# Scattering the experts' result rows to a place per token and choice, and collecting them with plain transfers

## The chip, the cores and the metric

The kernel runs on one core of a Trainium2 chip. The metric is the device time of one execution in microseconds (us). The kernel before took 2235.35 us, the median of three runs (2234.48 to 2235.82).

## What is computed

The reference runs four stages over N = 1250 tokens (nodes) of width D = 512: a graph attention, a mixture of experts, a message passing network and a spline network. The change touches the second alone. Cut to what matters:

```python
router_probs = softmax(x @ router_w.T)            # 64 experts
topk_p, topk_i = top_k(router_probs, 6)           # 6 choices per token
topk_p = topk_p / sum(topk_p)
# each expert takes the tokens that chose it, up to C = 234 of them
hg, hu = expert_in @ w_gate.T, expert_in @ w_up.T
expert_out = (silu(hg) * hu) @ w_down.T
sparse = segment_sum(gate * expert_out, token)    # a token's 6 rows are summed
out = shared_out + sparse
```

## The kernel before, in words

`attention` is followed by `feed_forward`, which is a layer norm, `routing` and `experts`. At the end of `experts` stands a second block that this text calls the collecting stage. Each block ends in a barrier of all engines.

**Attention.** While its scores run, POOL clears half of the DRAM tensor `yrows` (L624), 16 MB, from a tile of zeros.

**Routing.** DVE finds for each token and choice k the slot (a row of a table of 128 places times 128 columns, two columns per expert) and writes it to `c.kidx`. It fills `entry` (token number and gate, L1016 and L1018), and POOL scatters the entries to the DRAM table `slots` in 60 indirect DMAs (L873). A token's 125-row batches (B = 125, NB = 10) are also stored as rows in DRAM (`nrows`, L847), ten stores by SP from four buffers.

**Experts.** Each of the 64 experts takes one pass of 128 rows, or two when more than 128 tokens chose it: 91 passes here, 27 experts with two and 37 with one. The number of passes comes from a table, and each engine loops with a register count (`Passage`). In a pass PE runs 12 matmuls of gate and up (L1196), 6 matmuls of the down projection of the pass before (L1208) and two transposes of `he` (L1226). After an expert's last pass it turns the token rows of the expert two further on (`turn`, L1183, 8 transposes). ACT does the silu (L1273), the high parts of x (L1275), copies the down result out of PSUM to `y` (L1278), copies the turned `he` to `hh` (L1281), and rounds the next experts' weights to their high part (L1241, L1247). DVE makes the low parts of the weights (L1301 `wgl`, L1308 `wdl`; two operands in SBUF each), `he` (L1332), `xl` (L1314) and `hl` (L1339). POOL gathers the token rows of expert e + 2 by two indirect DMAs once turn e is done (L1157). SP loads the weights, 1.5 MB per expert, and stores each `y` (256 KB, L1133) to a column of `yrows`, so that a row's place there is its slot. `y` has two buffers for each parity of the expert, one per pass; ACT waits before an expert's first pass for the stores of the expert two before (`s_st`). The last down result goes through `ylast` (L1286, L1147).

**Collecting.** For each of the ten batches POOL gathers six times 125 rows of `yrows` by the slots in `kidx` (L1357), into one of PS = 4 buffers. PE adds the six and turns them in one go: 24 matmuls against the identity into one PSUM bank (L1369). DVE adds the bank to `xT` (L1379). Then the next block's layer norm begins with PE's L285.

Of the kernel before, what the change touches and what calls it, by code (L numbers as in the profile page):

```python
# [21 lines left out]
P = 128  # L22
N = 1250
# [28 lines left out]
DUMP = P * CH  # L52

# [278 lines left out]
def attention(c, d):  # L332

    nc = c.nc
    with ExitStack() as ctx:
# [280 lines left out]
        with nc.Block() as block:  # L616
            @block.gpsimd
            def _(pool):
# [4 lines left out]
                second = d["yrows"][0:DUMP, :].rearrange("(p e h) f -> p e h f", p=P, h=2)[:, :, 1, :]  # L623
                pool.dma_start(second, nought[:, :].rearrange("p (o n) -> p o n", o=1).broadcast_to([P, NE, D]))\  # L624
# [175 lines left out]
def routing(c, d, wexp, s_rgu, s_rdn, ahead):  # L800

    nc = c.nc
    with ExitStack() as ctx:
# [21 lines left out]
        entry = sb("entry", [B, NB, TOPK, 2], F32)  # L825
        ecol = sb("ecol", [B, NB, NE], F32)
        tok = sb("tok", [B, NB], F32)
        before = sb("before", [B, B], F16)
        ones16 = sb("ones16", [B, B], F16)
        zero = sb("zero", [1, D], F32)  # L830
        blank = sb("blank", [P, CH + 1, 2], F32)
# [6 lines left out]
        with nc.Block() as block:  # L838
            @block.sync
            def _(sp):  # L840
# [3 lines left out]
                sp.dma_start(d["yrows"][DUMP:DUMP + 1, :], zero[0:1, 0:D]).then_inc(s_init, 16)  # L844
# [8 lines left out]
                sp.wait_ge(s_init, 32)  # L853

            @block.gpsimd
            def _(pool):
                pool.memset(zero[:, :], 0.0)
                pool.memset(blank[:, :, 0], float(N))
                pool.memset(blank[:, :, 1], 0.0).then_inc(s_zero, 1)
# [4 lines left out]
                pool.iota(tok[:, :], pattern=[[B, NB]], base=0, channel_multiplier=1,  # L864
# [4 lines left out]
                pool.wait_ge(s_init, 32)  # L869
# [91 lines left out]
            def _(dve):  # L961
# [109 lines left out]
def experts(c, d, wexp, s_rgu, s_rdn):  # L1071

    nc = c.nc
    with ExitStack() as ctx:
        sb = lambda name, shape, dt: ctx.enter_context(nc.sbuf_tensor(name, shape, dt))
        table = sb("table", [CH, P, 2], F32)
        idx = sb("idx", [CH, P], U32)
        gates = sb("gates", [CH, P], F32)
# [7 lines left out]
        y = sb("y", [CH, 2, 2, D], F32)  # L1086
        ylast = sb("ylast", [CH, D], F32)
        s_tab, s_idx, s_blank, s_t, s_xh, s_xl, s_gu, s_sg, s_he, s_th, s_hh, s_hl, s_dn, s_y, s_ghi, s_glo, s_dhi, \
            s_dlo, s_end = (c.sem("ex_" + n) for n in (
                "tab", "idx", "blank", "t", "xh", "xl", "gu", "sg", "he", "th", "hh", "hl", "dn", "y", "ghi", "glo",  # L1090
                "dhi", "dlo", "end"))
        s_g = [c.sem(f"ex_g{i}") for i in range(2)]
        s_st = [c.sem(f"ex_st{i}") for i in range(2)]
        ydst = d["yrows"][0:DUMP, :].rearrange("(p e) f -> p e f", p=CH)
# [11 lines left out]
        with nc.Block() as block:  # L1106
            @block.sync
            def _(sp):
                sp.dma_start(table[:, :, :], d["slots"][0:DUMP, :].rearrange("(p e) t -> p e t", p=CH))\
                    .then_inc(s_tab, 16)  # L1110
                pas = Passage(c, sp, "sp")
                pas.total("spn")
                col = sp.alloc_register("ycol")
                sp.reg_mov(col, 1)
# [4 lines left out]
                for e in range(-1, NE):  # L1119
                    if e + 1 + WR < NE:  # L1120
                        sp.wait_ge(s_glo, e + 2)
                        load(e + 1 + WR, GU, s_rgu)
                        sp.wait_ge(s_dlo, e + 2)
                        load(e + 1 + WR, DN, s_rdn)
                    if e < 0:
                        continue
                    if e == 1:
                        sp.wait_ge(s_st[0], 16)
                    n = pas.sum("spn", e, 2 * e)
                    with sp.Fori(0, pas.count(e)) as k:  # L1130
                        sp.wait_ge(s_y, n + k + 2)
                        to = sp.snap(col, min_val=0, max_val=P - 1)
                        sp.dma_start(ydst[:, bass.ds(to, 1), :], y[:, e % 2, bass.ds(k, 1), :])\  # L1133
                            .then_inc(s_st[e % 2], 16)
                        sp.reg_mov(col, sp.to_reg(k + 2 * e))
                    pas.add("spn", e)
                    pas.fetch(e + 1)
# [14 lines left out]
            def _(pool):  # L1152
# [1004 lines left out]
```

## Time and profile before

| what | us |
|---|---|
| median of three runs | 2235.35 |
| the profiled execution's own time | 2243.05 |
| its span, first to last instruction | 2241.3 |
| experts, 609 to 1126 | 517 |
| collecting, 1126 to 1226 | 100 |

The profiled execution took 1.7 us more than its span, and 7.7 us (0.34%) more than the median. The mean granted clock of TensorE was 0.951 of full speed. Times in the rows are from the start of the span; "idle" in brackets is the time for which the engine stood before that instruction, with what ended it. PE is TensorE's matmuls, PEld its weight loads, POOL is GpSimd, SP the engine that issues most transfers. For an indirect DMA the duration shown is the time on POOL, not that of the data.

### The profile page before, as it was taken

Reading aid. Unit: us, or ns where it says so; the run is one execution under the profiler, and the core shown is the slowest. Engines: PE = TensorE matmul, PEld = TensorE weight load, DVE = VectorE, ACT = ScalarE, POOL = GpSimd, SP = SyncE. Lnnn points to the kernel's source line nnn. Section 1 sums busy time; section 2 is a strip of 40 time slices with the busy share of each in tenths; the row PEclk is TensorE's granted clock in tenths of the full one; section 3 lists DMA queues with packets and bytes.
Section 4 is the critical chain, followed back from the end, with each engine's and each line's share of the span. In section 5 each row is a group of like instructions: output and inputs, shape, how many; then the busy total and the mean of one; then the engine's idle time right before and its main releaser. Section 6 shows DMA issues by size and latency. Waiting matters only on the chain. (4 is left out here: it accounts for less than half of the span.)

```text
span 2241.3 us, 35000 instructions
## 1 busy us (share of the span) xinstructions
PE 1940.6 (87%) x10201; PEld 1481.8 (66%) x10201; DVE 1346.8 (60%) x1861; ACT 1100.6 (49%) x1719; POOL 645.2 (29%) x468
## 2 busy tenths in 40 slices
PE   4875997979889999999967769999899984899998
PEld 2554443445467777777755358888668854798997
DVE  6783788154257667777601535555433349999996
ACT  2663664221157667667600146666322226767664
POOL 3001100007644334444275067777200005000000
PEclk8998998979989999999989889999999997999999
DMA  2202931113168769787555167777301140000001
GB/s 85 80 14 53 364 91 51 35 55 103 13 228 306 272 224 331 283 304 281 180 151 175 40 159 188 193 194 186 86 28 34 38 167 2 1 1 1 1 1 47
DMA packets 121605, 282.66 MB, mean 126 GB/s; under 512 B 51616, under 2 KB 58778, under 8 KB 111966
## 3 DMA queue, kind: packets, MB, share of 16 engines
q1 hardware_dynamic: 53646, 189.25, 24.7%
q0 software_dynamic: 67792, 91.34, 14.4%
q8 instruction: 85, 1.39, 0.3%
q14 instruction: 82, 0.67, 0.1%
HBM read 242.05 MB, written 53.89 MB: 132 GB/s over the span
## 5 line engine op out<-in xcount | busy, mean ns | idle before, releaser
L2070 PE MATMUL ps<-ft,kw 128*128 128x157 f32 x2304 | 327.6, 301 | 38.6 <-DVE ft L1994 24.4
L2070 PEld LDWEIGHTS ps<-ft,kw 128*128 128x128 f32 x2304 | 314.3, 191 | 52.7 <-DVE ft L1994 31.5
L1157 POOL DMA_INDIRECT xg<-nrows,idx x128 | 211.4, 1651 | 271.4 <-PE ps L1183 242.0
L1475 POOL DMA_INDIRECT pg<-prows,srcI x170 | 209.9, 1234 | 79.0 <-issue 46.2
L1506 PE MATMUL ps<-ehot,msg 125*128 125x125 f32 x1360 | 164.4, 280 | 17.2 <-ACT ehot L1598 11.4
L1506 PEld LDWEIGHTS ps<-ehot,msg 125*128 125x128 f32 x1360 | 158.9, 195 | 30.4 <-issue 19.2
L1196 PE MATMUL ps<-wh,xh 128*128 128x512 f32 x364 | 151.6, 416 | 6.3 <-DVE xl L1314 4.5
L2018 ACT ACTIVATE ksq<-ksrc,kn 128x942 f32<-128x942 f32 (+2 forms) x120 | 110.1, 920 | 94.5 <-DVE cube L1977 94.3
L1301 DVE TENSOR_TENSOR wgl<-wexp,wh 128x2048 fp32r<-128x2048 f32 x64 | 146.6, 2290 | 0.3 <-issue 0.3
L1241 ACT ACTIVATE wh<-wexp 128x2048 fp32r<-128x2048 f32 x64 | 122.6, 1917 | 44.3 <-PEq L838 44.3
L1196 PE MATMUL ps<-wgl,xh 128*128 128x512 f32 x364 | 143.2, 393 | 0.0
L1196 PE MATMUL ps<-wh,xl 128*128 128x512 f32 x364 | 142.8, 392 | 0.0
L1937 POOL COPY ksrc<-nT 128x628 f32<-128x628 f32 x8 | 10.5, 1308 | 453.9 <-SPq L1929 250.9
L1584 ACT ACTIVATE msg<-epre 125x1024 f32<-125x1024 f32 x85 | 89.3, 1054 | 69.7 <-DVE epre L1538 56.8
L1977 DVE SCALAR_TENSOR_TENSOR cube<-ksrc,kn,ksq 128x942 f32<-128x942 f32 (+2 forms) x120 | 119.5, 1010 | 1.7 <-ACT ksq L2018 0.9
L1548 DVE TENSOR_TENSOR ST<-ST,ps 128x500 f32 x43 | 29.1, 676 | 137.2 <-PE ps L1506 61.1
L1538 DVE TENSOR_TENSOR epre<-ps,pg 125x1024 f32<-125x1024 f32 x85 | 101.3, 1219 | 13.7 <-DMA pg<-prows,srcI 8.6
L1332 DVE SCALAR_TENSOR_TENSOR he<-esg,gates,ps 128x256 f32<-128x256 f32 x91 | 43.4, 477 | 92.5 <-ACT esg L1273 89.2
L1183 PE MATMUL ps<-ident,xg 128*128 128x128 f32 x512 | 71.5, 285 | 30.3 <-DMA xg<-nrows,idx 29.5
L1369 PE MATMUL ps<-ident,part 125*128 125x125 f32 x480 | 69.4, 293 | 31.1 <-DMA part<-yrows,kidx 29.1
L1273 ACT ACTIVATE esg<-ps 128x256 f32<-128x256 f32 x91 | 35.0, 384 | 112.6 <-PE ps L1196 112.5
L873 POOL DMA_INDIRECT slots<-entry,kidx x60 | 71.6, 1194 | 55.9 <-issue 55.9
(298 smaller groups left out, 4265.5 us busy)
## 6 DMA issues: line engine op xcount, KB each, us to landing
wexp<-wexp_d SPq DMA_DIRECT2D x64, 1024.0 KB
wexp<-wexp_d SPq DMA_DIRECT2D x64, 512.0 KB
yrows<-y SPq DMA_DIRECT2D x91, 256.0 KB
yrows<-nought POOLq DMA_DIRECT2D x1, 16384.0 KB, 57.2
attr<-attr_d SPq DMA_DIRECT2D x42, 250.0 KB
kw<-kw_d SPq DMA_DIRECT2D x2, 4608.0 KB
qs<-qk SPq DMA_DIRECT2D x32, 156.2 KB, 6.8
ks<-qk SPq DMA_DIRECT2D x32, 156.2 KB, 7.2
```

What stands on the lines that cost most here:

```text
L873: pool.indirect_dma_start(d["slots"], bass.IndirectOffsetOnAxis(ap=c.kidx[:, b, k:k + 1], axis=0), entry[:, b, k, :], None, bounds_check=D ...
L1157: pool.indirect_dma_start(xg[:, e % 2, h, :], None, d["nrows"], bass.IndirectOffsetOnAxis(ap=idx[:, 2 * e + h:2 * e + h + 1], axis=0), bou ...
L1196: mm = pe.matmul(c.psf[:, GATE:GATE + 2 * FE], lhs[:, k, :], rhs, start=(k == 0 and i == 0), stop=(k == KD - 1 and i == 2))
L1241: act.activation(wh[:, s, GU], wexp[:, r, GU], ACT.Copy).then_inc(s_ghi, 1)
L1301: dve.tensor_tensor(gl[:, e % WG, :], wexp[:, r, GU], wh[:, s, GU].bitcast(F32), ALU.subtract)\
L1475: pool.indirect_dma_start(pg[:, p % 4, t % 2, :], None, d["prows"], bass.IndirectOffsetOnAxis(ap=c.srcI[:, t:t + 1], axis=0)).then_inc(s_g ...
L1506: mm = pe.matmul(c.ps[:, ACC, m * W:m * W + W], msg[:, u % 2, q, m * P:m * P + P], hot[:, q, :], start=(q == 0), stop=(q == last))
L1538: dve.tensor_tensor(pre[:, p % 3, :, :], c.ps[0:B, at:at + 2, :], pg[:, p % 4, :, :], ALU.add)\
L1584: act.activation(msg[:, u % 2, q:q + 2, :], pre[:, p % 3, :, :], ACT.Relu).then_inc(s_msg, 1)
L1977: dve.scalar_tensor_tensor(cube[:, j % RT, cs], x, kcol(NEG, j), sq[:, j % 2, cs], ALU.add, ALU.mult).then_inc(s_cube, 1)
L2018: act.activation(sq[:, j % 2, cs], x, ACT.Square, bias=kcol(NEG, j)).then_inc(s_sq, 1)
L2070: mm = pe.matmul(c.ps[:, bank + m // 2, m % 2 * CB:m % 2 * CB + CB], w[:, k, f, m * P:m * P + P], ft[:, f % RF, a:a + CB], start=False, st ...
```

## The change

`yrows` now has one row per token and choice, 7500 rows rounded up to 7552, where before it had one per slot. POOL clears all of it in attention. Each entry of `slots` carries a third word, the row's home: 6 * token + choice; empty slots carry 7500, which is out of bounds and so is skipped. In `experts` the stores move from SP to POOL: for each pass POOL waits until the last scatter of this parity has landed (`s_st`), copies the column of homes to `pick`, waits for it and for `y`, and issues an indirect DMA that scatters the rows of `y`. `y` has one buffer per parity instead of two, and ACT now waits for `s_st` before each pass's copy to `y`; it also copies `hh` ahead of `y`. POOL gathers expert e + 3 ahead of the scatters of expert e, on the same condition as before (turn e + 1 done). SP only loads weights. In the collecting stage SP issues ten plain transfers of 125 partitions by 12 KB from `yrows`, one per batch, into PS = 6 buffers; DVE adds the upper three rows of each token to the lower three, and PE sums and turns the remaining three with 12 matmuls.

```diff
-                second = d["yrows"][0:DUMP, :].rearrange("(p e h) f -> p e h f", p=P, h=2)[:, :, 1, :]
-                pool.dma_start(second, nought[:, :].rearrange("p (o n) -> p o n", o=1).broadcast_to([P, NE, D]))\
+                pool.dma_start(d["yrows"].rearrange("(p r) f -> p r f", p=P),
+                               nought[:, :].rearrange("p (o n) -> p o n", o=1).broadcast_to([P, YR // P, D]))\
                     .then_inc(s_rows, 16)
...
+                pool.iota(entry[:, :, :, 2], pattern=[[B * TOPK, NB], [1, TOPK]], base=0, channel_multiplier=TOPK,
                           allow_small_or_imprecise_dtypes=True)
...
-                        dve.scalar_tensor_tensor(junk[:, b, k, :], key[:, b, :], k8[:, b, k:k + 1], gate[:, b, :],
-                                                 ALU.is_equal, ALU.mult, accum_out=entry[:, b, k, 1:2])
-                        ins = dve.tensor_copy(entry[:, b, k, 0:1], tok[:, b:b + 1])
+                        ins = dve.scalar_tensor_tensor(junk[:, b, k, :], key[:, b, :], k8[:, b, k:k + 1], gate[:, b, :],
+                                                       ALU.is_equal, ALU.mult, accum_out=entry[:, b, k, 1:2])
...
-        y = sb("y", [CH, 2, 2, D], F32)
+        y = sb("y", [CH, 2, D], F32)
...
+                for e in range(WR, NE):
+                    sp.wait_ge(s_glo, e - WR + 1)
+                    load(e, GU, s_rgu)
+                    sp.wait_ge(s_dlo, e - WR + 1)
+                    load(e, DN, s_rdn)
...
+                pool.wait_ge(s_idx, 3)
+                for q in range(2):
+                    pool.dma_start(d["spare"][q * P:q * P + P, :], c.one[:, :]).then_inc(s_st[q], 16)
...
+                def scatter(q, source, n, free):
+                    column = bass.ds(pool.snap(col, min_val=0, max_val=P), 1)
+                    picked, there = pool.snap(n + 1), pool.snap(n + 2)
+                    pool.wait_ge(s_st[q], free)
+                    pool.sem_inc(s_mark, 1)
+                    pool.tensor_copy(pick[:, q:q + 1], home[:, column]).then_inc(s_pick, 1)
+                    pool.wait_ge(s_pick, picked)
+                    pool.wait_ge(s_y, there)
+                    pool.sem_inc(s_mark, 1)
+                    pool.indirect_dma_start(
+                        d["yrows"], bass.IndirectOffsetOnAxis(ap=pick[:, q:q + 1], axis=0), source, None,
+                        bounds_check=N * TOPK - 1, oob_is_err=False).then_inc(s_st[q], 16)
+
+                pool.wait_ge(s_t, 1)
+                gather(2)
                 for e in range(NE):
-                    pool.wait_ge(s_t, e + 1)
-                    if e + 2 < NE:
-                        gather(e + 2)
+                    q = e % 2
+                    if e + 3 < NE:
+                        pool.wait_ge(s_t, e + 2)
+                        gather(e + 3)
+                    n, m = pas.sum("pooln", e, 2 * e), pas.sum(f"pool{q}", e // 2, e // 2 * 2)
+                    with pool.Fori(0, pas.count(e)) as k:
+                        scatter(q, y[:, q, :], n + k, pool.snap((m + k + 1) * 16))
+                        pool.reg_mov(col, pool.to_reg(k + 2 * e))
...
-                    if e >= 2:
-                        act.wait_ge(s_st[q], pas.sum(f"act{q}", e // 2, e // 2 * 2) * 16)
...
-                        act.wait_ge(s_dn, n + k + 1)
-                        act.activation(y[:, q, bass.ds(k, 1), :].rearrange("p o f -> p (o f)"), c.ps[:, DOWN, :],
-                                       ACT.Copy).then_inc(s_y, 1)
+                        down_done, free = act.snap(n + k + 1), act.snap((m + k + 1) * 16)
                         act.wait_ge(s_th, n + k + 1)
                         act.activation(hh[:, :, :].rearrange("p k n -> p (k n)"), c.psf[:, TURN:TURN + 2 * CH], ACT.Copy)\
                             .then_inc(s_hh, 1)
+                        act.wait_ge(s_dn, down_done)
+                        act.wait_ge(s_st[q], free)
+                        act.activation(y[:, q, :], c.ps[:, DOWN, :], ACT.Copy).then_inc(s_y, 1)
...
-    PS = 4
+    PS = 6
...
+            @block.sync
+            def _(sp):
                 for b in range(NB):
                     if b >= PS:
-                        pool.wait_ge(s_sum, b - PS + 1)
-                    for k in range(TOPK):
-                        pool.indirect_dma_start(
-                            part[:, b % PS, k, :], None, d["yrows"],
-                            bass.IndirectOffsetOnAxis(ap=c.kidx[:, b, k:k + 1], axis=0)).then_inc(s_p[b % PS][k], 16)
+                        sp.wait_ge(s_sum, b - PS + 1)
+                    sp.dma_start(part[:, b % PS, :, :],
+                                 d["yrows"][b * B * TOPK:(b + 1) * B * TOPK, :].rearrange("(p k) f -> p k f", p=B))\
+                        .then_inc(s_p[b % PS], 16)
...
+                def half(b):
+
+                    dve.wait_ge(s_p[b % PS], 16 * (b // PS + 1))
+                    near, far = part[:, b % PS, 0:TOPK // 2, :], part[:, b % PS, TOPK // 2:, :]
+                    dve.tensor_tensor(near, near, far, ALU.add).then_inc(s_half, 1)
```

## Rows read from the trace of the kernel before

**Rows 1.** Busy time by stretch: experts and collecting; engines, granted clock, DMA share, GB/s.
```profile
core 0: us, PE busy (x) PEld busy (x) DVE busy (x) ACT busy (x) POOL busy (x), PEclk, DMA share, GB/s
609.00:1126.00 517.00, 477.29 (x2338) 378.09 (x2338) 356.22 (x498) 342.55 (x586) 213.12 (x129) 0.98 0.75 263
1126.00:1226.00 100.00, 69.62 (x481) 60.40 (x482) 6.76 (x10) 0.00 (x0) 72.22 (x60) 0.93 0.58 155
```

**Rows 2.** Groups of instructions by line, collecting stage: busy us, mean ns, idle before.
```profile
L1357 POOL DMA_INDIRECT part<-yrows,kidx x60 | 72.2, 1204 | 52.1 <-ACTq L1350 34.1 <-issue 18.0
L1369 PEld LDWEIGHTS ps<-ident,part 125*128 125x128 f32 x480 | 60.2, 198 | 40.5 <-DMA part<-yrows,kidx 35.5 <-issue 3.9 <-DVE xT L1379 1.0
L1379 DVE TENSOR_TENSOR xT<-xT,ps 128x500 f32<-128x500 f32 x10 | 6.8, 676 | 96.1 <-PE ps L1369 96.1
```

**Rows 3.** Timeline around the collecting stage: its first and last instructions.
```profile
1122.90 0.60 ACT L1286 ACTIVATE ylast<-ps 128x512 f32<-128x512 f32 x1 [2.21 <-PE ps L1208]
1124.38 0.34 SPq L1147 DMA_DIRECT2D yrows<-ylast  x1
1127.64 1.23 POOL L1357 DMA_INDIRECT part<-yrows,kidx  x1 [34.15 <-ACTq L1350]
...
1133.59 6.64 PE L1369 MATMUL ps<-ident,part 125*128 125x125 f32 x34 [10.73 <-DMA part<-yrows,kidx]
...
1223.36 0.67 DVE L1379 TENSOR_TENSOR xT<-xT,ps 128x500 f32<-128x500 f32 x1 [8.17 <-PE ps L1369]
...
1225.79 1.52 PE L285 MATMUL ps<-xT,meanw 128*128 128x512 f32 x3 [2.46 <-PEq L100]
```

**Rows 4.** Busy time by stretch: nrows stores (125 rows), first loads (dstI, 125 rows), experts with one pass.
```profile
493.00:501.00 8.00, 6.67 (x66) 6.50 (x66) 2.54 (x9) 0.67 (x2) 0.00 (x0) 0.50 0.34 130
2.00:2.40 0.40, 0.00 (x0) 0.00 (x0) 0.00 (x0) 0.00 (x0) 0.23 (x1) 1.00 0.31 90
842.00:856.00 14.00, 13.12 (x68) 10.51 (x67) 12.40 (x14) 11.35 (x16) 8.11 (x5) 1.00 1.01 355
```

**Rows 5.** Waits in the experts stage: who waited for what, us in total, times, longest.
```profile
POOL xg L1157 <- PE ps L1183: 242.0, 59, 9.3
PE ps L1183 <- DMA xg<-nrows,idx: 29.5, 15, 13.6
```

**Rows 6.** Timeline of one two-pass expert: POOL, DVE, ACT and PE.
```profile
795.91 2.65 POOL L1157 DMA_INDIRECT xg<-nrows,idx  x1 [6.32 <-PE ps L1183]
798.87 1.00 POOL L1157 DMA_INDIRECT xg<-nrows,idx  x1 [0.30 <-issue]
...
795.39 2.29 DVE L1301 TENSOR_TENSOR wgl<-wexp,wh 128x2048 fp32r<-128x2048 f32 x1
797.60 1.22 DVE L1308 TENSOR_TENSOR wdl<-wexp,wh 128x1024 fp32r<-128x1024 f32 x1
...
804.42 0.60 ACT L1278 ACTIVATE y<-ps 128x512 f32 x1 [0.53 <-PE ps L1208]
804.91 0.38 ACT L1281 ACTIVATE hh<-ps 128x256 fp32r<-128x256 f32 x1
805.18 1.06 ACT L1247 ACTIVATE wh<-wexp 128x1024 fp32r<-128x1024 f32 x1
806.13 1.92 ACT L1241 ACTIVATE wh<-wexp 128x2048 fp32r<-128x2048 f32 x1
...
804.11 0.38 PE L1226 MATMUL ps<-ident,he 128*128 128x128 f32 x2
```

**Rows 7.** Scatters to slots in routing: group by line.
```profile
L873 POOL DMA_INDIRECT slots<-entry,kidx x59 | 70.5, 1194 | 55.5 <-issue 55.5
```

**Rows 8.** Timeline: a gather, the turn that used it, and POOL after the next turn.
```profile
837.09 2.64 POOL L1157 DMA_INDIRECT xg<-nrows,idx  x1 [6.34 <-PE ps L1183]
840.03 1.00 POOL L1157 DMA_INDIRECT xg<-nrows,idx  x1 [0.30 <-issue]
...
846.56 1.09 PE L1183 MATMUL ps<-ident,xg 128*128 128x128 f32 x8 [0.40 <-DMA xg<-nrows,idx]
```

**Rows 9.** DMA issues: size and us from issue to landing.
```profile
yrows<-ylast SPq DMA_DIRECT2D x1, 256.0 KB, 2.0
```

**Rows 10.** Busy time by stretch: the clock before and after PE's idle time at 1124.
```profile
1124.00:1134.00 10.00, 0.41 (x2) 0.41 (x3) 0.00 (x0) 0.00 (x0) 5.14 (x5) 0.57 0.31 86
1134.00:1144.00 10.00, 9.07 (x57) 8.69 (x56) 0.68 (x1) 0.00 (x0) 8.12 (x7) 0.75 0.64 170
```

More of the change, by code:

```diff
@@ L52 @@
 DUMP = P * CH
+YR = -(-N * TOPK // P) * P
 _WIDTHS = [("bq", 2), ("bk", 2), ("ba", KD), ("bf", KD), ("b2", KD), ("bih", 12), ("bhh", 12), ("gamma", KD),
@@ L1075, in experts @@
         sb = lambda name, shape, dt: ctx.enter_context(nc.sbuf_tensor(name, shape, dt))
-        table = sb("table", [CH, P, 2], F32)
+        table = sb("table", [CH, P, 3], F32)
         idx = sb("idx", [CH, P], U32)
+        home = sb("home", [CH, P + 1], U32)
+        pick = sb("pick", [CH, 2], U32)
         gates = sb("gates", [CH, P], F32)
@@ L1085, in experts @@
         hh, hl = (sb("h" + n, [P, 2, CH], F32R) for n in "hl")
-        y = sb("y", [CH, 2, 2, D], F32)
+        y = sb("y", [CH, 2, D], F32)
         ylast = sb("ylast", [CH, D], F32)
         s_tab, s_idx, s_blank, s_t, s_xh, s_xl, s_gu, s_sg, s_he, s_th, s_hh, s_hl, s_dn, s_y, s_ghi, s_glo, s_dhi, \
-            s_dlo, s_end = (c.sem("ex_" + n) for n in (
+            s_dlo, s_pick, s_mark = (c.sem("ex_" + n) for n in (
                 "tab", "idx", "blank", "t", "xh", "xl", "gu", "sg", "he", "th", "hh", "hl", "dn", "y", "ghi", "glo",
-                "dhi", "dlo", "end"))
+                "dhi", "dlo", "pick", "mark"))
         s_g = [c.sem(f"ex_g{i}") for i in range(2)]
         s_st = [c.sem(f"ex_st{i}") for i in range(2)]
-        ydst = d["yrows"][0:DUMP, :].rearrange("(p e) f -> p e f", p=CH)
         GU, DN = slice(0, WGU), slice(WGU, WEXP)
@@ L1171, in _ @@
+                ends = [pool.snap((pas.sum(f"pool{q}", NE // 2, NE) + 1) * 16) for q in range(2)]
+                last = pool.snap(ends[0] + 16)
+                scatter(0, ylast[:, :], pas.sum("pooln", NE, 2 * NE), ends[0])
+                pool.wait_ge(s_st[1], ends[1])
+                pool.wait_ge(s_st[0], last)
             @block.tensor
@@ L1295, in _ @@
                 dve.tensor_copy(gates[:, :], table[:, :, 1]).then_inc(s_idx, 1)
+                dve.memset(home[:, P:], N * TOPK)
+                dve.tensor_copy(home[:, 0:P], table[:, :, 2]).then_inc(s_idx, 1)
                 def weights(e):
@@ L1365, in _ @@
                         pe.wait_ge(s_x, b - 1)
-                    for k in range(TOPK):
-                        pe.wait_ge(s_p[b % PS][k], 16 * (b // PS + 1))
+                    pe.wait_ge(s_half, b + 1)
+                    for k in range(TOPK // 2):
                         for m in range(KD):
                             mm = pe.matmul(c.ps[:, b % 2, m * B:m * B + B], part[:, b % PS, k, m * P:m * P + P],
-                                           c.ident[0:B, 0:B], start=(k == 0 and m == 0), stop=(k == TOPK - 1),
+                                           c.ident[0:B, 0:B], start=(k == 0 and m == 0), stop=(k == TOPK // 2 - 1),
                                            skip_group_check=True)
@@ L2149 @@
     d["out"] = nc.dram_tensor("out_d", (P, KD, N), F32, kind="ExternalOutput").ap()
-    for name, shape in (("slots", ((CH + 1) * P, 2)), ("nrows", (N, D)), ("yrows", (DUMP + 1, D)), ("prows", (N, D)),
+    for name, shape in (("slots", ((CH + 1) * P, 3)), ("nrows", (N, D)), ("yrows", (YR, D)), ("spare", (2 * P, 1)), ("prows", (N, D)),
                         ("qk", (2, 2, HV, N))):
```

71 lines of the change are left out of this document (22 added, 49 removed).

## The prediction

> **What bounds the kernel now.** I read the busy time by stretch first. In the experts stage PE is busy for 477 of 517 us, and no other engine for more than 356 (its own weight loads aside) [rows 1]: PE sets the pace, and every wait that it gets lengthens the stage. In the collecting stage PE is busy for 70 of 100 us. The groups by line say why: 60 gathers of 1.204 us on POOL with 0.30 us between them (18.0 us over 59 gaps) make 60 * 1.504 = 90 us, and PE's weight loads stood idle for the gathered rows, 35.5 us in 42 waits [rows 2]. So POOL's issuing bounds that stage. From the first gather at 1127.64 to PE's first matmul of the next block at 1225.79 lie 98.15 us [rows 3]; this is what the change goes for. The waits in the experts stage show POOL idle for 242 us on PE's turns [rows 5], the room into which the scatters are put.
>
> **Collecting stage, after.** What it removes: the 60 gathers, half of PE's matmuls. What it adds: ten transfers of 1.536 MB and a DVE addition per batch. Each transfer has 125 rows on the chip's side. The row to read is that of the nrows stores, also 125 rows and also issued by SP, up to four of them under way: the 16 DMA engines are busy for 0.34 of the time and move 130 GB/s [rows 4]. That is 5 engines of 16, working without a gap. A load of 125 rows shows 0.31 at 90 GB/s, where the rows are short (680 bytes); in the experts stage, with 128-row weights, the share is 1.01 and the rate 355 GB/s. So I take 130 GB/s: 1.536 MB / 130 GB/s = 11.8 us for each, 118 us for ten, since they all queue on the same engines. In front stands the landing time of one transfer, 2.0 us [rows 9]. Behind the last stand its half sum on DVE, 1536 columns at the 2290 ns per 2048 of L1301 [rows 6] = 1.7 us, 12 matmuls at the 198 ns of PEld plus one pipeline = 2.7 us, the addition to xT 0.7 us [rows 2], and from its end at 1224.03 to 1225.79 the barrier, 1.8 us [rows 3]. Sum 2.0 + 118.2 + 1.7 + 2.7 + 0.7 + 1.8 = 127.1 us, so **+29 us** against 98.15. All other DVE and PE work (1.7 + 0.7 and 2.4 us a batch) hides behind the 11.8 us transfers; at 355 GB/s it would hide behind 4.3 us too. Bounds: 5 engines at the 355/16 GB/s of one give 111 GB/s, +49 us; all 16 at 355 GB/s give 43.3 us for the data and 52.2 in all, -46 us.
>
> The Trainium skill, "DMA: Bandwidth & Descriptors", section "Bandwidth", has the rule that transfers of 1 MiB and more reach 75% of peak and more. By it the change would gain some 46 us here; the nrows row speaks against it for 125 rows, and I go by the row.
>
> **Experts stage: the scatter's round trip.** A two-pass expert now uses one buffer y twice. Take the one whose lead-in is in rows 6. The preceding expert's y is ready at about 795.6, when DVE's wgl has begun (795.39). The gather that POOL starts at 795.91 takes 2.65 us where the next takes 1.00: it ends 0.26 us before DVE's wdl does (798.82), so indirect DMAs do not get on while DVE subtracts weights. The scatter stands in the gather's place and ends at 798.56. Two gathers follow, 0.30 + 1.00 + 0.30 + 1.00, to 801.16. The copy to pick, its semaphores and the loop's registers are not in this trace: between the 0.30 us of a gap and about 1.0 us; I take 0.5. The scatter of the first y costs the 1.19 us of a scatter to slots [rows 7] and is issued by 802.85. It has to land before ACT may write the second y. The nearest row for an indirect DMA of 250 KB is the first one of the collecting stage: issued by 1128.87 on idle DMA engines, used at 1133.59, 4.7 us [rows 3]. That gives 807.57. With hh copied first (he is turned by 804.5), ACT could write the second y at 804.8, and hl, wgl and the lock come 0.35 us earlier, so the wait is 807.2 - 804.8 = 2.4 us. ACT has 2.9 us of weight rounding behind it [rows 6] and was just in time for the next silu, and PE waits for that, so the delay reaches PE in full: 27 * 2.4 = **+65 us**. Bounds: with the 2.0 us of a store that SP issues [rows 9] there is no wait, 0 us; with 5.5 us (a gather issued by 841.03 and used at 846.56 under full DMA load, rows 8) and 1.0 us for the registers the wait is 3.7 us, +100 us.
>
> The Trainium skill, "DMA: Bandwidth & Descriptors", section "Anatomy of one DMA", gives 2.0 us plus bytes / 436 GB/s for a DMA that POOL issues, 2.6 us here. By that estimate the wait is 0.3 us, +8 us in all; the gather's 4.7 us is measured in this trace, and I keep it.
>
> **Experts stage: gathers.** The scatter of the last pass stands before the gathers, so these end about 1.3 us later. In a run of one-pass experts a gather's data came 5.5 us after issue and PE was already waiting 0.4 us [rows 8], so there each turn is late by up to 1.3 us, shared by two experts: 0.65 * 37 = 24 us at most. Against it, longer two-pass experts relieve the DMA engines, part of the 29.5 us that PE waits for gathers [rows 5] less the 13.6 us at the start goes, and a scatter skips the empty rows (7500 written, where 91 * 128 = 11,648 were). I take **+8 us**, bounds -15 and +40.
>
> **Small parts.** Last store: SP issued it at 1124.38, 2.0 us to landing; POOL's takes from 1123.6 1.19 + 4.7 us, to 1129.5 instead of 1126.4, **+3 us**. Clock: after 10 us in which PE did little the granted clock is 0.57 there and 0.75 in the next 10 us [rows 10]; PE will be busy for 2.4 of 12 us in the collecting stage, so the next block begins at the low level: **+2 us**, 0 to 5. Routing: POOL's iota and memset come in its idle time before the first scatter to slots, the 60 removed copies of L1018 save nothing because POOL's 60 * 1.5 us is the longer, and PE ends that stage. At the start of experts, DVE's copy to home (0.3 us) and POOL's two spare transfers lie under the 13.6 us for which PE waits for the first gather [rows 5]. Without that cover they cost 0.3 and about 3 us. Clearing yrows moves 15.5 MB where it moved 16, beside attention: 0. SP's weight loads already left when DVE was done: 0.
>
> **Sum:** 29 + 65 + 8 + 3 + 2 = +107 us. The profiled execution took 2243.05, 7.7 us more than the median, so 2350 us on its scale and 2342 on that of the median.
>
> **Rivals.** (1) *The scatter lands in time*: 2.0 to 3 us. For it: the landing time of the stores; against it: every indirect DMA in the trace takes 4.7 us or more. Then 29 + 8 + 3 + 2 and up to 8 us: 2280 us. (2) *The other side, all 16 engines carry the collecting transfers, and the scatter lands in time*: place, the ten transfers; price, -46 instead of +29; it decides from about 200 GB/s on, where ten take 77 us, the stage is 12 us shorter than now, and the other +13 are just paid. For it only that these are loads with 12 KB per row, not stores of 2 KB; against it the 0.31 of the first loads. With -46 + 8 + 3: 2200 us. (3) *16 engines, but the scatter's wait stays*: -46 + 65 + 8 + 3 = 2265 us. (4) *POOL becomes the bound*: in one-pass experts it has 5.5 us for pick, a scatter and two gathers, 0.5 + 1.5 + 2.6 = 4.6 us, of which DVE's 3.4 us of subtractions block starts. If one more instruction per expert falls into that time, each of the 64 experts waits another 1 us or so, and the scatter's wait goes to its upper bound, 35 us more: 107 + 35 + 64, 2441 us. (5) The change doesn't do what it says: nothing in the code speaks for it.
>
> **Numbers.** Forecast 0.56 (own range 2300 to 2385), (1) 0.19, (2) 0.09, (3) 0.07, (4) 0.08, rest 0.01. The range 2255 to 2390 takes in the forecast with its bounds, (1) and (3). A measurement of this kernel can tell 0.2% (4.5 us) from no change. Faster 0.10, the same 0.02, slower 0.88.
>
> **What would show it.** In the profile after: DMA share near 0.33 through the collecting stage and PE waiting there for DMA at every batch, 115 us or more from the first transfer; ACT's copy to y waiting for a DMA in 27 passes by 2 to 3 us, and PE's share in the experts stage down; POOL busy for over 300 us in it. The forecast is wrong if the share in the collecting stage is near 1, or if ACT never waits for the scatter.

## The result and the profile after

| | before | after |
|---|---|---|
| median of four runs, us | 2234.91 (2234.27 to 2235.82) | 2319.80 (2307.45 to 2325.63) |
| profiled execution, us | 2243.05 | 2325.63 |
| its span, us | 2241.3 | 2323.8 |
| mean granted clock | 0.951 | 0.924 |
| experts stage, us | 518.7 | 579.5 |
| collecting stage, us | 98.1 | 126.8 |
| all behind it, us | 1015.6 | 1011.2 |

The ratio is 1.037, with a 95% interval of 1.035 to 1.040: slower by 85 us, where 107 were forecast. Here and below the experts stage runs from POOL's memset of xg to the first collecting issue, the collecting stage from there to the first weight transfer (`w<-w_d`) of the next block. These times come from one profiled execution each, and they scatter: in the seven profiles of kernels whose experts code is that of the changed kernel the experts stage takes 572 to 586 us, and the stretch behind collecting, the same code in all kernels here, takes 1005 to 1027.

The same stretches as [rows 1], after, and the middle of the collecting stage by itself (engines, granted clock, DMA share, GB/s):

```profile
core 0: us, PE busy (x) PEld busy (x) DVE busy (x) ACT busy (x) POOL busy (x), PEclk, DMA share, GB/s
609.00:1185.00 576.00, 494.43 (x2338) 392.47 (x2338) 358.65 (x497) 339.77 (x585) 328.72 (x314) 0.94 0.64 221
1185.00:1313.00 128.00, 50.62 (x241) 48.60 (x242) 23.54 (x20) 0.00 (x0) 0.00 (x0) 0.63 0.29 120
1188.00:1308.00 120.00, 47.95 (x230) 46.25 (x231) 22.86 (x19) 0.00 (x0) 0.00 (x0) 0.63 0.30 128
```

The collecting stage moves 128 GB/s with a DMA share of 0.30, as the nrows stores did [rows 4]: 0.30 of 16 engines is the work of 5. In the experts stage PE has the same 2338 records as before but is busy for 17 us longer (494.43 against 477.29), and its idle time has grown by 42 us, from 40 to 82. The timeline of the last two batches in the collecting stage shows what each waits for:

```profile
1291.62 1.76 DVE L1388 TENSOR_TENSOR part<-part 125x1536 f32<-125x1536 f32 x1 [9.15 <-DMA part<-yrows]
1302.98 1.76 DVE L1388 TENSOR_TENSOR part<-part 125x1536 f32<-125x1536 f32 x1 [9.01 <-DMA part<-yrows]
...
1304.89 5.45 PE L1377 MATMUL ps<-ident,part 125*128 125x125 f32 x24 [6.91 <-DVE part L1388]
1310.38 0.67 DVE L1396 TENSOR_TENSOR xT<-xT,ps 128x500 f32<-128x500 f32 x1 [5.05 <-PE ps L1377]
1312.62 0.36 SPq L280 DMA_DIRECT2D w<-w_d  x1
```

11.36 us lie between two batches, of which DVE waits 9 for the transfer. PE's 24 records (the trace shows two for each of the 12 matmuls) take 5.45 us at a granted clock of 0.58.

In the experts stage, the groups of instructions by line, POOL's and the first matmuls (busy us, mean ns, idle before):

```profile
L1203 PE MATMUL ps<-wh,xh 128*128 128x512 f32 x364 | 157.8, 434 | 6.7 <-DVE xl L1323 4.2 <-issue 2.5
L1127 POOL DMA_INDIRECT xg<-nrows,idx x128 | 150.8, 1178 | 58.9 <-issue 49.7 <-PE ps L1190 7.5 <-DVE home L1304 1.8
L1203 PE MATMUL ps<-wh,xl 128*128 128x512 f32 x364 | 148.5, 408 | 0.0
L1203 PE MATMUL ps<-wgl,xh 128*128 128x512 f32 x364 | 148.2, 407 | 0.0
L1154 POOL DMA_INDIRECT yrows<-y,pick x91 | 121.4, 1335 | 122.3 <-ACT y L1289 54.0 <-POOL pick L1150 48.6 <-issue 19.7
L1150 POOL COPY pick<-home 128x1 uint32 x92 | 54.4, 591 | 61.3 <-DMA yrows<-y,pick 60.7 <-issue 0.3
```

The same matmuls before, at line L1196:

```profile
L1196 PE MATMUL ps<-wh,xh 128*128 128x512 f32 x364 | 151.6, 416 | 6.3 <-DVE xl L1314 4.5 <-issue 1.8
L1196 PE MATMUL ps<-wgl,xh 128*128 128x512 f32 x364 | 143.2, 393 | 0.0
L1196 PE MATMUL ps<-wh,xl 128*128 128x512 f32 x364 | 142.8, 392 | 0.0
```

Their differences, 6.2 + 5.0 + 5.7 us, come to the 17 us: no new work, but work at a lower clock, 0.94 where it was 0.98. POOL no longer waits for PE's turns (242.0 us before [rows 5], 3.7 us now). It waits for its scatters to land (60.7 us), for y (54.0 us) and for its own steps: the copy of a 128x1 column is held up (591 ns on average where the median is 203), and in 50 passes the scatter starts 0.97 us after the copy's end (48.6 us). The waits from 623 us on (us in total, times, longest), first before, then after:

```profile
PE ps L1183 <- DMA xg<-nrows,idx: 15.9, 14, 3.5
```

```profile
POOL pick L1150 <- DMA yrows<-y,pick: 60.7, 27, 4.0
POOL yrows L1154 <- POOL pick L1150: 48.6, 50, 1.0
PE ps L1190 <- DMA xg<-nrows,idx: 38.9, 13, 6.2
ACT y L1289 <- DMA yrows<-y,pick: 23.6, 18, 2.4
PE ps L1233 <- DVE he L1341: 17.8, 17, 1.8
POOL xg L1127 <- PE ps L1190: 3.7, 2, 2.7
```

PE waits 38.9 us for gathered rows where it waited 15.9, and 17.8 us for he where before PE has no such wait. 23 + 18 and the 17 us of the clock make 58 of the 61 us by which the stage has grown. ACT waits for a scatter before it copies y in 18 passes, 1.3 us each on average; PE's own wait for y is no more than 1.1 us in all. One late gather, POOL and then DVE, ACT and PE:

```profile
865.87 1.05 POOL L1154 DMA_INDIRECT yrows<-y,pick  x1 [0.97 <-POOL pick L1150]
867.43 1.02 POOL L1127 DMA_INDIRECT xg<-nrows,idx  x1 [0.51 <-issue]
868.75 2.25 POOL L1127 DMA_INDIRECT xg<-nrows,idx  x1 [0.30 <-issue]
871.01 0.30 POOL L1150 COPY pick<-home 128x1 uint32 x1
872.28 1.05 POOL L1154 DMA_INDIRECT yrows<-y,pick  x1 [0.97 <-POOL pick L1150]
...
867.84 2.29 DVE L1310 TENSOR_TENSOR wgl<-wexp,wh 128x2048 fp32r<-128x2048 f32 x1
870.05 1.22 DVE L1317 TENSOR_TENSOR wdl<-wexp,wh 128x1024 fp32r<-128x1024 f32 x1
...
873.00 0.60 ACT L1289 ACTIVATE y<-ps 128x512 f32<-128x512 f32 x1 [0.40 <-DMA yrows<-y,pick]
...
876.37 1.49 PE L1190 MATMUL ps<-ident,xg 128*128 128x128 f32 x8 [4.19 <-DMA xg<-nrows,idx]
```

POOL's second gather falls under DVE's subtraction and takes 2.25 us. It ends at 871.00; PE, which could have turned its rows 4.19 us earlier, begins at 876.37, 5.4 us after the issue, as in [rows 8].

Two theories had to be told apart for each stage. Collecting: 5 engines because of 125 rows, or a limit of bytes. Experts: the scatter's round trip to y, late gathers, or POOL full.

### The profile page after: what moved, and what is told of

The parts are those of the page before. It is cut to its first block and busy times, and to the rows that moved or that the text cites. A ratio compares the mean times of both kernels' runs of the same rounds, so it can differ in the third digit from the quotient of the medians.

```text
span 2323.8 us, 34764 instructions
## 1 busy us (share of the span) xinstructions
PE 1938.8 (83%) x9961; PEld 1484.6 (64%) x9961; DVE 1360.1 (59%) x1813; ACT 1100.6 (47%) x1719; POOL 691.0 (30%) x595
## 5 line engine op out<-in xcount | busy, mean ns | idle before, releaser
L1127 POOL DMA_INDIRECT xg<-nrows,idx x128 | 150.8, 1178 | 58.9 <-issue 49.7
L1203 PE MATMUL ps<-wh,xh 128*128 128x512 f32 x364 | 157.8, 434 | 6.7 <-DVE xl L1323 4.2
L1154 POOL DMA_INDIRECT yrows<-y,pick x91 | 121.4, 1335 | 122.3 <-ACT y L1289 54.0
L1203 PE MATMUL ps<-wh,xl 128*128 128x512 f32 x364 | 148.5, 408 | 0.0
L1203 PE MATMUL ps<-wgl,xh 128*128 128x512 f32 x364 | 148.2, 407 | 0.0
L1377 PE MATMUL ps<-ident,part 125*128 125x125 f32 x240 | 50.3, 399 | 81.9 <-DVE part L1388 81.9
L1377 PEld LDWEIGHTS ps<-ident,part 125*128 125x128 f32 x240 | 48.3, 311 | 84.0 <-issue 53.0
```

The source lines that it names most:

```text
L1127: pool.indirect_dma_start(xg[:, e % 2, h, :], None, d["nrows"], bass.IndirectOffsetOnAxis(ap=idx[:, 2 * e + h:2 * e + h + 1], axis=0), bou ...
L1154: pool.indirect_dma_start(d["yrows"], bass.IndirectOffsetOnAxis(ap=pick[:, q:q + 1], axis=0), source, None, bounds_check=N * TOPK - 1, oob ...
L1203: mm = pe.matmul(c.psf[:, GATE:GATE + 2 * FE], lhs[:, k, :], rhs, start=(k == 0 and i == 0), stop=(k == KD - 1 and i == 2))
L1377: mm = pe.matmul(c.ps[:, b % 2, m * B:m * B + B], part[:, b % PS, k, m * P:m * P + P], c.ident[0:B, 0:B], start=(k == 0 and m == 0), stop= ...
```

## Experiments on the two halves of the change

**Only the new collecting** in the kernel before (what is added then are rows in the order of the experts' places; transfers, sums and their sizes are those of the changed kernel):

```diff
-    PS = 4
+    PS = 6
...
-                    for k in range(TOPK):
-                        pool.indirect_dma_start(
-                            part[:, b % PS, k, :], None, d["yrows"],
-                            bass.IndirectOffsetOnAxis(ap=c.kidx[:, b, k:k + 1], axis=0)).then_inc(s_p[b % PS][k], 16)
+                    sp.dma_start(part[:, b % PS, :, :],
+                                 d["yrows"][b * B * TOPK:(b + 1) * B * TOPK, :].rearrange("(p k) f -> p k f", p=B))\
+                        .then_inc(s_p[b % PS], 16)
...
```

> The kernel before, with only the collecting stage exchanged: ten plain 1.5 MB transfers by SP, half sum on DVE, 12 matmuls. It reads the first 7500 rows of yrows in slot order, so the rows' assignment to tokens is left out. If the parts add, this is the +29 us of the collecting stage alone: 2264 us (2258 to 2268), experts stage unchanged at 517 us. Rival (the loss of the collecting stage comes from the scattered writes before it, still under way or spread over DRAM): 2190 to 2235 us here.

Measured: 2269.64 us (2265.42 to 2275.97), ratio 1.013 [1.010, 1.015] to a before of 2237.62. Collecting 128.1 us, experts 520.6. That is the +29 of the forecast, though 2 us above the range expected.

**Only the new experts stage**, with the old collecting by 60 gathers in the changed kernel:

```diff
-                    sp.dma_start(part[:, b % PS, :, :],
-                                 d["yrows"][b * B * TOPK:(b + 1) * B * TOPK, :].rearrange("(p k) f -> p k f", p=B))\
-                        .then_inc(s_p[b % PS], 16)
+                    for k in range(TOPK):
+                        pool.indirect_dma_start(
+                            part[:, b % PS, k, :], None, d["yrows"],
+                            bass.IndirectOffsetOnAxis(ap=c.hidx[:, b, k:k + 1], axis=0)).then_inc(s_p[b % PS][k], 16)
```

hidx holds 6 * token + choice.

> The changed kernel, with the collecting stage of before: 60 gathers by POOL, now by the index 6 * token + choice, and 24 matmuls a batch. If the parts add, this is the cost of the experts stage alone: 2235 + 58 = 2293 us (2280 to 2305), the collecting stage back at 98 us. Rival (the experts stage's loss is partly the clock after the slow collecting stage or layout): below 2270 us.

Measured: 2289.99 us (2286.93 to 2295.04), ratio 1.023 [1.021, 1.026]. Experts 576.8 us, collecting 98.5. The parts add: 1.3% and 2.3% make 3.6% of the 3.7%. So of 83 us (3.7% of 2235), 29 lie in collecting and 52 in the experts stage. The profile has 58 us in this experts stage; its stretches ahead and behind, where the code of the kernel is nearly that of before, are 4 and 11 us shorter, which is within their scatter.

**ACT's order alone** (hh ahead of y), in the kernel before:

```diff
-    act.wait_ge(s_dn, n + k + 1)
-    act.activation(y[:, q, bass.ds(k, 1), :] ... c.ps[:, DOWN, :], ACT.Copy).then_inc(s_y, 1)
     act.wait_ge(s_th, n + k + 1)
     act.activation(hh ... ACT.Copy).then_inc(s_hh, 1)
+    act.wait_ge(s_dn, down_done)
+    act.activation(y[:, q, bass.ds(k, 1), :] ... c.ps[:, DOWN, :], ACT.Copy).then_inc(s_y, 1)
```

> The kernel before with one small part of the change alone: ACT copies hh ahead of y instead of behind it; stores, buffers and collecting stay as they were. Expected: hl is ready about 0.35 us earlier in each of the 91 passes, but PE's next matmuls wait for y and hl both, and y comes as much later: within 5 us of the kernel before, ratio 0.998 to 1.002. Rival: the order is itself a good part of the 52 us that the changed experts stage costs without the new collecting (y is later by the copy to hh in each of 91 passes, so the down matmuls are; up to 91 x 0.35 = 32 us): 2245 to 2268 us where before is 2235.

Measured: 2242.03 us (2237.97 to 2247.47) against 2247.89 for the kernel before on that chip, ratio 0.997 [0.996, 0.998]. The order is no cost but a small gain, 7 us, a little more than the 5 us allowed for; the experts stage took 509.9 us. If the parts add here too, the scatters and what comes with them cost about 59 us, not 52.

## Experiments on collecting: how many engines, and how fast each

**112 and 13 rows.** The changed kernel, each transfer in two:

```diff
-    sp.dma_start(part[:, b % PS, :, :], d["yrows"][...].rearrange("(p k) f -> p k f", p=B)).then_inc(s_p[b % PS], 16)
+    for lo, hi in ((0, 112), (112, B)):
+        sp.dma_start(part[lo:hi, b % PS, :, :], rows[lo:hi, :, :]).then_inc(s_p[b % PS], 16)
```

> The changed kernel, with each collecting transfer split into one of 112 rows (16 engines' worth: 112 = 16 * 7) and one of 13 rows. Five-engine theory (125 rows go over 5 of the 16 DMA engines): the share of busy DMA engines in the collecting stage rises from 0.30 to 0.8 or more, a batch takes 4 to 5.5 us instead of 11.4, the stage about 55 to 62 us instead of 127, the kernel about 2320 - 68 = 2252 us. Rival (the source rows in DRAM or the 12 KB rows limit the rate, whatever the engines): the stage stays at 115 us or more and the kernel at 2310 or more.

Measured: 2269.08 us (2261.51 to 2272.9), ratio 1.013 [1.010, 1.016]; collecting 75.3 us. The middle of its collecting stage, by stretch:

```profile
1200.00:1240.00 40.00, 27.56 (x143) 26.48 (x142) 12.55 (x11) 0.00 (x0) 0.00 (x0) 0.71 1.01 236
```

All 16 engines work (share 1.01), so the number of rows did hold eleven of them idle. But they move only 236 GB/s, and the stage stays 13 us above the 62 expected at most: a 12,288-byte packet takes 793 ns (median), where it took 461 ns in the changed kernel. A second limit appears.

**Other rows, and shorter ones.** Two edits to that kernel, one at a time:

```diff
-    rows = d["yrows"][b * B * TOPK:(b + 1) * B * TOPK, :].rearrange("(p k) f -> p k f", p=B)
+    rows = d["wexp"][b, 0:B, :].rearrange("p (k f) -> p k f", k=TOPK)
```

> Left out: the experts' rows are not added; the collecting stage reads weight rows instead. The kernel with the 112 and 13 row transfers, whose collecting stage moved 240 GB/s with all 16 engines at work (12,288-byte packets of 793 ns), with the source changed from yrows to the experts' weights: same shape, same 12 KB per row, same destination, but the tensor that the experts stage reads at 355 GB/s in rows of 8 and 4 KB. If the limit lies with the tensor yrows (where it stands in memory, or that it was just written), a packet takes 460 to 560 ns, a batch 4.3 us, the stage 52 to 58 us. If it lies with packets of 12 KB or the order of rows on the engines, a packet stays near 790 ns and the stage near 75 us.

```diff
-    sp.dma_start(part[lo:hi, b % PS, :, :], rows[lo:hi, :, :]).then_inc(s_p[b % PS], 16)
+    for k in (0, TOPK // 2):
+        sp.dma_start(part[lo:hi, b % PS, k:k + TOPK // 2, :], rows[lo:hi, k:k + TOPK // 2, :]).then_inc(s_p[b % PS], 16)
```

> The kernel with the 112 and 13 row transfers, each cut once more into rows of 3 choices (6 KB) each, so four transfers per batch. If the 240 GB/s come from 12 KB packets on 16 engines, 6 KB packets take 260 to 300 ns, a batch 4.3 to 5 us, the stage 52 to 60 us. If it is the place of yrows or a limit on bytes whatever the packet, a 6 KB packet takes about 395 ns and the stage stays within 3 us of 75. If the uneven 13 rows were the limit (8 rows on 13 engines, 7 on the others), nothing changes either, but then the mean DMA share would be under 0.95.

Measured, one execution each: 2276.12 and 2274.89 us, collecting 74.8 and 75.9 us, against 75.3. Neither the tensor nor the length of a row is the limit: packets of other rows took 800 ns, those of half the length 362 ns, a little less than half.

**128 rows, and 112 rows alone.** First the changed kernel with one transfer per batch of 128 rows, the last three unused:

```diff
-        part = ctx.enter_context(nc.sbuf_tensor("part", [B, PS, TOPK, D], F32))
+        part = ctx.enter_context(nc.sbuf_tensor("part", [P, PS, TOPK, D], F32))
...
+                    at = b * B * TOPK
                     sp.dma_start(part[:, b % PS, :, :],
-                                 d["yrows"][b * B * TOPK:(b + 1) * B * TOPK, :].rearrange("(p k) f -> p k f", p=B))\
+                                 d["yrows"][at:at + P * TOPK, :].rearrange("(p k) f -> p k f", p=P))\
...
-                    near, far = part[:, b % PS, 0:TOPK // 2, :], part[:, b % PS, TOPK // 2:, :]
+                    near, far = part[0:B, b % PS, 0:TOPK // 2, :], part[0:B, b % PS, TOPK // 2:, :]
```

> The changed kernel with one edit: each collecting transfer reads 128 rows of 12 KB into 128 partitions (the last three belong to the next batch and are not used), one transfer of 1.573 MB instead of 125 rows. Neither another source tensor nor rows half as long changed the 240 GB/s of the 112 and 13 row transfers. Theory A, the limit is on the SBUF side: with 112 rows an engine writes 7 partitions that do not line up with eights, and 13 rows all go to the last partitions, so several engines write into the same eight at once; with 128 rows every engine has eight partitions of its own as the experts' weights have. Then packets take about 550 ns, the rate is that of the weights, 355 GB/s, a batch 4.4 us, and the stage 2 + 44 + 7 = 50 to 56 us: 2244 to 2252 us. Theory B, 240 GB/s is what 16 engines get for reads issued in this stage whatever the rows: 6.6 us per batch, the stage 75 to 78 us, 2270 us. Rival C: PE at the low clock (24 matmul records of 0.2 us per batch) becomes the bound: 5.0 to 5.4 us per batch, 58 to 62 us.

Then the kernel of 112 and 13 rows without the 13:

```diff
-    for lo, hi in ((0, 112), (112, B)):
+    for lo, hi in ((0, 112),):
```

> Left out: rows 112 to 124 of each batch are neither loaded nor added. The kernel with the 112 and 13 row transfers without its 13-row transfers, 1.376 MB per batch. If the 13 rows, all going to the last two groups of eight partitions, were what held the rate at 240 GB/s, the 112-row transfers alone run at 330 to 355 GB/s: 3.9 to 4.2 us per batch, or 5 where PE at the low clock is the bound, stage 50 to 58 us, packets 550 ns. If it is that seven rows per engine do not line up with eights, packets stay at 700 to 790 ns, 5.6 us per batch, stage 65 to 69 us.

Measured: with 128 rows 2256.37 us (2250.12 to 2262.8) against 2249.78 for the kernel before, ratio 1.003 [1.001, 1.005]. The kernel before, run beside it, is 0.6% slower than in the first comparison too (2249.78 against 2235), so the ratio counts: 2242 us where before takes 2235. Why it was slower then was not looked into; the profiles of this comparison have 1023 to 1027 us behind collecting, where those of the comparisons before it have 1005 to 1018. With 112 rows alone 2276.13 us, one execution. By stretch, 128 rows and then 112 rows alone:

```profile
1182.00:1210.00 28.00, 20.05 (x151) 19.41 (x152) 15.91 (x13) 0.00 (x0) 0.00 (x0) 0.85 1.01 427
```

```profile
1200.00:1210.00 10.00, 7.38 (x49) 7.03 (x48) 4.46 (x5) 0.00 (x0) 0.00 (x0) 0.83 1.02 285
1210.00:1220.00 10.00, 7.03 (x47) 6.71 (x46) 4.15 (x5) 0.00 (x0) 0.00 (x0) 0.83 1.00 273
```

The DMA share is 1 in both. With 128 rows the engines move 427 GB/s, a 12,288-byte packet takes 460 ns as with 5 engines, and collecting takes 47.6 us, less than the 50 to 56 expected and half of before. With 112 rows a packet takes 704 ns and the stage 60.7 us, between the two outcomes that were expected: the 13 rows account for part of the loss (793 against 704 ns), what comes with 112 rows in place of 128 for the larger part. Theory B falls. Rival C falls as well, as this line of the kernel with 128 rows shows:

```profile
1185.95 10.48 PE L1378 MATMUL ps<-ident,part 125*128 125x125 f32 x72 [15.71 <-DVE part L1389]
```

The first batches keep PE busy for 10.48 us without a gap. Its granted clock is 0.50 from 1180 to 1190, 0.98 in the next ten us and 1.00 in the ten after; from then on a batch's 24 records take 2.91 us, less than the 3.7 us of its transfer.

What slows the packets with 112 rows was not tried by itself; both ends of the transfer changed with the number of rows. 112 rows over 16 engines would be seven for each, but no trace here shows which engine takes which row. The Trainium skill, "SBUF — State Buffer", section "Door 1: The DMA port swizzle", has 16 ports, each serving two groups of four partitions, and in a transfer of 128 partitions each engine serves one port. It does not say what happens with 112. If seven rows per engine, cut across groups of four, put two engines on one port at times, packets would take longer: my guess, not shown. 460 against 704 and 793 ns does not speak against it; no run here shows a port.

## Experiments on the experts stage: y, gathers, POOL

**Two buffers y** (and two columns of pick) per parity, as the kernel before had, so that the second pass waits for no scatter of the first:

```diff
-    y = sb("y", [CH, 2, D], F32);     pick = sb("pick", [CH, 2], U32)
+    y = sb("y", [CH, 2, 2, D], F32);  pick = sb("pick", [CH, 2, 2], U32)
...
+    act.wait_ge(s_st[q], pas.sum(f"act{q}", e // 2, e // 2 * 2) * 16 + 16)
     with act.Fori(0, count) as k:
...
-        act.wait_ge(s_st[q], free)
```

> The changed kernel, with two buffers y and two columns of pick per parity, so that neither ACT nor POOL waits within a two-pass expert for the first pass's scatter (POOL's second pass under a branch in place of a loop). Round-trip theory (the single buffer costs the experts stage most of its 61 us): ACT's 23.6 us of waits for the scatter and most of PE's 17 us of extra waits for he go, PE's waits for gathers shrink too since POOL is ahead: experts stage 20 to 45 us shorter, kernel 2275 to 2300 us. Rival (POOL's own work per pass is the bound: pick, registers, scatter, two gathers, and DVE's lock): ACT's waits go but PE waits for gathers instead, and the kernel stays above 2305 us.

Measured: 2305.73 us (2304.26 to 2308.27), ratio 1.029 [1.027, 1.031]; experts 559.2 us, 20 less. The stage is at the low end of what was expected, the time above it (2275 to 2300). Two waits of this kernel from 623 us on:

```profile
ACT esg L1285 <- DMA yrows<-y,pick: 23.8, 18, 2.9
PE ps L1195 <- DMA xg<-nrows,idx: 23.8, 12, 4.2
```

So the edit did not take ACT's wait for scatters away. It moved it: in the changed kernel ACT waits 23.6 us in 18 passes ahead of y, here 23.8 us in 18 places ahead of an expert's first silu (esg). What is gone is POOL's wait for the landing between two passes (60.7 us). PE waits 15 us less for gathered rows (23.8 against 38.9), 2 us less for he (15.5 against 17.8), and is busy for 5 us less (489.3 against 494.4): these make the 20 us. In the changed kernel the round trip reached PE mainly through gathers that POOL issued late.

**A third buffer xg**, gathers one expert further ahead:

```diff
-        xg = sb("xg", [CH, 2, 2, D], F32)
+        xg = sb("xg", [CH, 3, 2, D], F32)
...
-                    if e + 3 < NE:
+                    if e + 4 < NE:
                         pool.wait_ge(s_t, e + 2)
-                        gather(e + 3)
+                        gather(e + 4)
...
-                    pe.wait_ge(s_g[q], 32 * (e // 2 + 1))
+                    pe.wait_ge(s_g[e % 3], 32 * (e // 3 + 1))
```

> The changed kernel with a third buffer xg: at the same point, after the turn of expert e + 1, POOL gathers for expert e + 4 instead of e + 3, so each gather has one expert more (about 6 to 14 us) to land. Theory A, the gathers come late because they are issued late behind the scatters (PE waits 38.9 us for xg against 15.9 us before): the waits for xg, the 13 us at the start aside, all but disappear, experts stage 579.5 - 20 to -30, 2290 to 2300 us. Theory B, POOL as a whole is the bound (its instructions and the waits between them fill the time of a one-pass expert): a buffer more only moves the wait, POOL falls behind as before, and the time stays within 5 us of 2320.

Measured: 2306.68 us (2303.51 to 2310.12), ratio 1.032 [1.030, 1.033]; experts 562.0 us, 17.5 less, where 20 to 30 were expected and a time of 2290 to 2300. The waits of this kernel from 623 us on:

```profile
ACT y L1290 <- DMA yrows<-y,pick: 66.9, 27, 8.5
PE ps L1216 <- ACT y L1290: 23.6, 11, 6.1
PE ps L1191 <- DMA xg<-nrows,idx: 0.7, 1, 0.7
```

The wait for xg is gone (38.9 to 0.7 us), so POOL was late, not full. But ACT's wait for the scatter has grown from 23.6 us in 18 waits to 66.9 in 27, and PE now waits for y. In the changed kernel the two waits stand in for each other: where PE stands for rows, the scatter lands meanwhile.

**Two y together with the 112 and 13 rows:** the edits of those two kernels.

> The changed kernel with two edits at once: the collecting transfers split into 112 and 13 rows (alone: 2269.1 us, collecting stage 75.3 us) and two buffers y and two columns of pick per parity (alone: 2305.7 us, experts stage 559.2 us). If the two costs are independent, the collecting stage stays at 75 us and the experts stage at 559 us: 2269 - 14 to 2269 - 18, so 2251 to 2257 us. If a rival holds, that both draw on the same thing (the granted clock of the blocks behind, or a DMA state carried over), it stays within 5 us of 2269.

Measured: 2253.21 us (2238.48 to 2254.9), ratio 1.006 [1.003, 1.009]; experts 560.8, collecting 75.7. That is what two independent stages give.

**All three repairs:** 128 rows, two y, third xg; the edits are those shown.

> The version that might beat both kernels: the changed kernel with the 128-row transfers, two buffers y and two columns of pick per parity, and the third buffer xg. If all three repairs add: 2253 (two y, 75 us of collecting) less 20 to 24 for the 128 rows, less 10 to 17 for the buffer xg: 2212 to 2226 us, 0.4 to 1.0% faster than before. If two y and the third xg repair the same waits, the xg part is worth 0 to 5: 2224 to 2236, the same as before. If theory B of the 128 rows holds, 2236 to 2245.

Measured: 2221.49 us (2216.72 to 2224.1) against 2249.78 for the kernel before, ratio 0.988 [0.986, 0.990]: **faster than before by 1.2%**, more than expected (on the scale of 2235 it is 2208). Collecting 47.5 us, experts 537.6. Experts by stretch, and the one wait of ACT for scatters that is left, with PE's longest:

```profile
607.00:1144.00 537.00, 481.32 (x2338) 382.40 (x2338) 359.51 (x500) 342.59 (x586) 339.76 (x315) 0.97 0.69 237
```

```profile
ACT esg L1286 <- DMA yrows<-y,pick: 37.0, 28, 2.7
PE ps L1239 <- DVE he L1348: 24.7, 21, 2.3
```

Two y and the third xg together take 42 us off the experts stage, 20 and 17.5 alone, so neither makes the other needless. PE is busy for 481 us instead of 494, so 13 of the 17 us of the clock went with the waits. 19 us more than before remain. The two waits of the last fence are the candidate: with two y, ACT waits ahead of each expert until all scatters of the expert two back have landed, its silu comes late, so he does, and PE's matmuls wait 24.7 us for he, a wait that the kernel before does not have. Whether that is the rest was not tried.

## Why the prediction was right

It was right in sign, in range and in both main places; the sum was 22 us too high. For the experts stage, with the last store, it had 65 + 8 + 3 = 76 us where the profile has 61, and there the parts are not those that were forecast: part of the nearness is luck.

- **Collecting +29:** 126.8 us against 127.1. The rate of the nrows row held, though those were stores of 2 KB and these loads of 12 KB: a batch every 11.4 us, where 11.8 were forecast. The first half sum begins 13.9 us after the first issue (2.0 + 11.8). The agreement to 0.3 us is luck: the last half sum begins 117.2 us after the first issue, 3.0 earlier than forecast, and the last 12 matmuls took 5.45 us, not 2.7, because I priced them at the 198 ns of the full clock while writing that PE would be at the low one (at the full clock the 128-row kernel has 2.91). The Trainium skill, "DMA: Bandwidth & Descriptors", section "Bandwidth", would have had a gain; its measurements are for 128 partitions. For transfers of 125 rows its rule for 1 MiB and more does not hold, for 128 rows the 427 GB/s bear it out.
- **Round trip +65:** mis-sized. In the changed kernel ACT waits 23.6 us in 18 passes, where 2.4 us in each of 27 were forecast. The wait has that size only in the kernel with the third xg, where gathers are in time (66.9 us in 27 passes, 2.48 each), and there by errors that cancel. The step "4.7 us for an indirect DMA of 250 KB" fell. A scatter lands 1.9 us after its issue ends (in the 27 passes in which POOL waits for it, its next copy starts 1.5 to 4.0 us after that end, median 2.1):

```profile
1161.18 0.59 ACT L1289 ACTIVATE y<-ps 128x512 f32<-128x512 f32 x1
...
1162.64 0.98 POOL L1154 DMA_INDIRECT yrows<-y,pick  x1 [2.62 <-ACT y L1289]
1165.48 0.18 POOL L1150 COPY pick<-home 128x1 uint32 x1 [1.87 <-DMA yrows<-y,pick]
```

  From its start that is 2.8 us, near the 2.6 that the Trainium skill, "DMA: Bandwidth & Descriptors", gives by its formula in "Anatomy of one DMA"; the gather was the wrong neighbour. The missing 2.8 us came back as POOL's own time, for which I had 0.5: 0.87 us from y to the scatter's start, 0.97 from pick to scatter, and a copy that DVE's subtractions hold up as they hold up gathers (1.5 and 1.6 us in places). "The delay reaches PE in full" failed too: PE's waits for he grew by 17.8 us, and the 20 us that two y gave back came mostly by way of earlier gathers.
- **Gathers +8:** mis-sized. PE's wait for xg grew by 23 us, and the third buffer gave 17.5 back, inside the bounds of -15 and +40. I had the gathers late by one scatter, 1.3 us; it is a scatter, the gaps and the copy: in the timeline above 2.8 us lie between the end of one pair of gathers (871.00) and the start of the next (873.84), with the copy to pick and one scatter in them, though the y to be scattered had been ready since 867.78.
- **Clock +2:** the wrong place. Behind the collecting stage no loss shows (1011.2 us against 1015.6), but 2 us can't be told there. In the experts stage, where the sum had nothing, 17 us were lost: PE waits more, and 13 of the 17 came back when its waits were repaired.
- **Last store +3:** from ACT's ylast to the first collecting issue 7.6 us (1178.21 to 1185.79) where it was 4.7 [rows 3]: +2.8. Here too errors cancel: the landing took less than the 4.7 us forecast (2.6 from the scatter's end at 1183.20 to that issue), but the scatter started only 3.4 us after ylast was copied, where the forecast had nothing. What held it was not looked into.
- **Order of hh and y:** taken into the 2.4 us only; alone, in the kernel before, it gains 7 us.
- **Rivals:** that the scatter lands in time is out, ACT waits for it in 18 passes. 16 engines are out, share 0.30. POOL as the bound is out: it is busy for 328.7 of 576 us, and a buffer more frees PE at the same POOL work.

## What to carry to other kernels

Read the number of rows of a transfer before its size: 125 rows in 1.5 MB gave 128 GB/s, 128 rows with three of them useless 427. Where a change puts a round trip into a chain that another late transfer already delays, the two waits hide each other: with 38 us of one gone the other grew by 43, and the stage was only 17.5 us shorter. Remove both before the change is judged. And price the small steps around an indirect DMA (index copy, semaphore, registers), here 1.84 us together, as long as the landing.

## What the runs showed that was not expected

- 16 engines at work are not 16 engines at full rate: 12,288 bytes take 460 ns with 128 rows, 704 with 112, 793 with 112 and 13, at a DMA share of 1 each time.
- A POOL copy of 128x1 elements, 0.2 us by itself, is held for up to 2.2 us (203 ns median, 591 mean). In the changed kernel all 26 of 92 copies that take over 0.5 us lie almost wholly under DVE's subtractions of weights; 15 others that do take less.
- In the collecting stage PE's granted clock is 0.63 where the transfers bring 128 GB/s, 0.71 at 236 and 0.85 at 427, and the same 24 records take 5.45 us at the end of the first and 2.91 at the end of the last.
- Copying hh ahead of y, thought neutral, gains 0.3% in the kernel before. PE's busy time in the experts stage is 472.8 us where it was 477.3, and its wait for gathered rows 12.3 us where it was 15.9; why was not looked into.
